# A residual added by an accumulating DMA instead of GpSimd additions, in an attention and FFN layer

### Which function is being tuned?

```python
def _layernorm(x, axis=-1, eps=1e-05):
    m = jnp.mean(x, axis=axis, keepdims=True)
    v = jnp.var(x, axis=axis, keepdims=True)
    return (x - m) / jnp.sqrt(v + eps)

def _L0_xattn_ref(q, k, v, start_pos, mask):
    ...
    scores = jnp.einsum('bsgrd,btgd->bgrst', xq, xk) / math.sqrt(HEAD_DIM)
    scores = scores + mask
    probs = jax.nn.softmax(scores.astype(jnp.float32), axis=-1).astype(q.dtype)
    out = jnp.einsum('bgrst,btgd->bsgrd', probs, xv)
    return out.reshape(b, s, N_HEADS * HEAD_DIM)

def _L0_ffn_ref(x, A, B, Wr, br):
    ...
    router_logits = jnp.einsum('bsd,hd->bsh', x, Wr) + br
    scores = H * jax.nn.softmax(router_logits, axis=-1)
    low = jnp.einsum('bsd,hrd->bshr', x, A)
    out = jnp.einsum('bshr,hor,bsh->bso', low, B, scores)
    return SCALING * out

x = x + _L0_xattn_ref(_layernorm(x, axis=-1), ctx_1024, ctx_1024, 0, mask_SxS2_ff0)
x = x + _L0_ffn_ref(_layernorm(x, axis=-1), L0_ffn_A, L0_ffn_B, L0_ffn_Wr, L0_ffn_br)
```

### What does the change do?

The residual of a tile is added by one DMA from DRAM, issued by GpSimd, that accumulates the 1 MB of x onto `x1` in SBUF; before, four GpSimd additions took it from `x_in`. The transposes of `x1` and the statistics of the second norm wait for the whole transfer and no longer for a quarter. A buffer of `x_in` is free once the first norm has been applied. The slot tables of all five engines are laid out anew: BN2 0 and XT 0 stand in slot 13 of the next tile, RES in slot 7 of that tile, LOW, the router, LT and FIN in the tile after it.

```diff
--- before.py
+++ after.py
@@ -41,92 +41,92 @@
 PE_SLOTS = [
     ["SCORES", "TURN", "VALUES"],
     ["SCORES", "TURN", "VALUES"],
-    [(-2, "LT", 0), (-1, "XT", 0), "SCORES", "TURN", "VALUES"],
-    ["SCORES", (-1, "XT", 1), "TURN", "VALUES"],
-    ["SCORES", (-2, "FIN", 0), "TURN", "VALUES"],
-    ["SCORES", (-2, "FIN", 1), "TURN", "VALUES"],
+    [(-2, "LOW", 0), "SCORES", "TURN", "VALUES"],
     ["SCORES", "TURN", "VALUES"],
-    ["SCORES", "TURN", "VALUES", (2, "KALL", 0)],
-    ["SCORES", (-2, "FIN", 2), (-2, "FIN", 3), "TURN", "VALUES", (-1, "XT", 2)],
-    ["SCORES", (-1, "XT", 3), "TURN", "VALUES"],
-    ["SCORES", "TURN", "VALUES", (-1, "LOW", 0)],
+    ["SCORES", "TURN", "VALUES", (-2, "LOW", 1)],
+    ["SCORES", (2, "KALL", 0), "TURN", "VALUES"],
     ["SCORES", "TURN", "VALUES"],
     ["SCORES", "TURN", "VALUES"],
     ["SCORES", "TURN", "VALUES"],
-    ["SCORES", (-1, "LOW", 1), "TURN", "VALUES"],
+    ["SCORES", "TURN", (-2, "LT", 0), "VALUES", (-2, "FIN", 0)],
+    [(-2, "FIN", 1), "SCORES", "TURN", "VALUES"],
+    [(-2, "FIN", 2), "SCORES", "TURN", "VALUES"],
+    ["SCORES", "TURN", (-2, "FIN", 3), "VALUES", (-1, "XT", 0)],
+    ["SCORES", "TURN", (-1, "XT", 1), "VALUES", (-1, "XT", 2)],
     ["SCORES", "TURN", "VALUES"],
+    ["SCORES", "TURN", "VALUES", (-1, "XT", 3)],
 ]
 DVE_SLOTS = [
-    [(-1, "NORM", 4), (-2, "R", 4), "MASK0", "MASK1", (-2, "R", 5), (-1, "REC", 5)],
-    ["MASK0", (2, "BN1", 0), "MASK1"],
-    ["MASK0", "MASK1", (-1, "BN2", 1)],
-    ["MASK0", "MASK1", (-1, "NORM", 5), (2, "BN1", 1), (-1, "REC", 6)],
-    ["MASK0", "MASK1", (-2, "FIN", 0), (-1, "NORM", 6)],
-    ["MASK0", "MASK1"],
-    [(2, "KMAX", 0), (1, "DUP", 0), (-2, "FIN", 1), "MASK0", "MASK1", (-1, "REC", 7)],
-    [(2, "BN1", 2), (2, "KOP", 0), "MASK0", "MASK1", (-1, "NORM", 7)],
-    [(2, "KOP", 1), (0, "REC", 0), (2, "BN1", 3), (-2, "FIN", 2), "MASK0", (2, "AG1", 0), (-2, "FIN", 3), "MASK1"],
-    [(2, "KOP", 2), (2, "KOP", 3), (0, "NORM", 0), "MASK0", "MASK1", (2, "KOP", 4), (0, "REC", 1)],
-    [(2, "KOP", 5), (2, "KOP", 6), (1, "DUP", 1), "MASK0", (2, "KOP", 7), "MASK1"],
-    [(-1, "BN2", 2), (2, "KOP", 8), (2, "KV", 0), "MASK0", (0, "NORM", 1), "MASK1"],
-    [(0, "REC", 2), "MASK0", "MASK1"],
-    ["MASK0", (-1, "BN2", 3), "MASK1", (-1, "AG2", 0), (0, "NORM", 2), (0, "REC", 3)],
-    ["MASK0", (0, "BN2", 0), (-1, "R", 0), "MASK1", (-1, "R", 1)],
-    [(0, "NORM", 3), "MASK0", (-1, "R", 2), "MASK1", (2, "KV", 1), (0, "REC", 4), (-1, "R", 3)],
+    [(-2, "BN2", 1), (-2, "BN2", 2), "MASK0", (-1, "NORM", 4), "MASK1", (1, "DUP", 0), (-2, "BN2", 3)],
+    [(-1, "REC", 5), "MASK0", "MASK1", (-2, "AG2", 0), (2, "BN1", 0)],
+    [(-1, "NORM", 5), "MASK0", "MASK1", (-1, "REC", 6), (2, "BN1", 1)],
+    ["MASK0", "MASK1", (-1, "NORM", 6)],
+    ["MASK0", (2, "KMAX", 0), "MASK1", (2, "BN1", 2), (-2, "R", 0)],
+    [(-2, "R", 1), "MASK0", (-1, "REC", 7), "MASK1", (-2, "R", 2)],
+    ["MASK0", (-1, "NORM", 7), "MASK1", (-2, "R", 3), (2, "KOP", 0), (-2, "R", 4)],
+    ["MASK0", "MASK1", (2, "KOP", 1), (-2, "R", 5)],
+    [(2, "BN1", 3), (0, "REC", 0), "MASK0", "MASK1", (2, "KOP", 2), (0, "NORM", 0)],
+    ["MASK0", (-2, "FIN", 0), "MASK1", (2, "KOP", 3), (2, "AG1", 0)],
+    [(2, "KOP", 4), (2, "KOP", 5), (0, "REC", 1), "MASK0", (2, "KOP", 6), "MASK1"],
+    [(1, "DUP", 1), (-2, "FIN", 1), (2, "KOP", 7), "MASK0", (0, "NORM", 1), (-2, "FIN", 2), "MASK1", (0, "REC", 2)],
+    ["MASK0", (-2, "FIN", 3), "MASK1"],
+    ["MASK0", (0, "NORM", 2), (-1, "BN2", 0), (0, "REC", 3), "MASK1", (2, "KOP", 8)],
+    ["MASK0", "MASK1", (2, "KV", 0)],
+    [(0, "NORM", 3), (2, "KV", 1), "MASK0", "MASK1", (0, "REC", 4)],
 ]
 ACT_SLOTS = [
-    ["EXP", "SHIFT", (-2, "LT", 0)],
-    ["EXP", (-1, "XT", 0), "SHIFT"],
     ["EXP", "SHIFT"],
-    ["EXP", "SHIFT", (-1, "XT", 1)],
-    ["EXP", "SHIFT"],
-    ["EXP", "SHIFT", (1, "XN1", 1)],
+    [(1, "XN1", 0), "EXP", "SHIFT"],
+    [(1, "QH", 0), "EXP", "SHIFT"],
+    [(1, "XN1", 1), "EXP", "SHIFT"],
     ["EXP", "SHIFT"],
     ["EXP", "SHIFT"],
-    ["EXP", (-1, "XT", 2), "SHIFT"],
-    [(-1, "XT", 3), "EXP", (1, "QH", 1), "SHIFT"],
+    [(-2, "REXP", 0), "EXP", "SHIFT"],
+    ["EXP", "SHIFT"],
+    ["EXP", (-2, "LT", 0), "SHIFT"],
     ["EXP", "SHIFT"],
     ["EXP", "SHIFT"],
+    [(1, "QH", 1), "EXP", "SHIFT"],
+    ["EXP", "SHIFT", (-1, "XT", 0)],
     ["EXP", "SHIFT"],
-    ["EXP", "SHIFT"],
-    [(2, "XN1", 0), "EXP", "SHIFT"],
-    ["EXP", (-1, "REXP", 0), "SHIFT", (2, "QH", 0)],
+    [(-1, "XT", 1), (-1, "XT", 2), "EXP", "SHIFT"],
+    ["EXP", "SHIFT", (-1, "XT", 3)],
 ]
 POOL_SLOTS = [
+    ["REST", (1, "VL", 0)],
     ["REST"],
     ["REST"],
-    [(1, "QL", 0), (1, "VL", 0), "REST"],
+    ["REST", (-2, "LN2", 0), (1, "QL", 0)],
+    ["REST"],
+    ["REST", (1, "VL", 1)],
+    ["REST"],
+    ["REST", (-1, "RES", 0)],
     ["REST", (1, "QL", 1)],
-    ["REST"],
-    [(1, "VL", 1), "REST"],
-    ["REST"],
-    [(-1, "RES", 2), (-1, "RES", 3), "REST"],
     ["REST", (2, "LN1", 0)],
     ["REST"],
-    ["REST", (1, "QL", 2)],
-    ["REST", (1, "QL", 3), (0, "RES", 0)],
-    ["REST", (-1, "LN2", 0)],
     ["REST"],
     ["REST"],
-    ["REST", (0, "RES", 1)],
+    ["REST"],
+    ["REST", (1, "QL", 2)],
+    [(1, "QL", 3), "REST"],
 ]
 SP_SLOTS = [
-    [(1, "KT", 2)],
+    [(3, "X", 0)],
     [],
     [],
-    [(1, "KT", 3)],
-    [(1, "QT", 1)],
+    [(3, "CTX", 0)],
+    [(1, "QT", 2)],
+    [],
+    [],
+    [],
     [(-3, "OUT", 0)],
     [],
-    [],
-    [(3, "X", 0), (3, "CTX", 0)],
-    [(1, "QT", 2)],
-    [(1, "QT", 3)],
-    [],
-    [(2, "QT", 0), (2, "KT", 0)],
-    [],
-    [(2, "KT", 1)],
-    [],
+    [(2, "KT", 0)],
+    [(2, "KT", 1), (1, "QT", 3)],
+    [(2, "QT", 0)],
+    [(2, "KT", 2)],
+    [(2, "KT", 3)],
+    [(2, "QT", 1)],
 ]
 OF_BATCH = ("KT", "KMAX", "KOP", "KV", "DUP", "KALL", "VL", "CTX")
 
@@ -254,7 +254,7 @@
         pv_done = sem("pv_done")
         recip_ready = sem("recip_ready")
         normed = sem("normed")
-        added = sem("added")
+        added = [sem(f"added{i}") for i in range(2)]
         stats_done = [sem("stats1_done"), sem("stats2_done")]
         gathered = [sem("gathered1"), sem("gathered2")]
         ln_var_ready = [sem("ln1_var_ready"), sem("ln2_var_ready")]
@@ -291,7 +291,7 @@
         @block.sync
         def _(sp):
             def load_x(t):
-                wait_for(sp, added, NCH * (t - 3))
+                wait_for(sp, normalised, 2 * (t - 3))
                 sp.dma_start(x_in[t % 4][:], x[t * P:(t + 1) * P, :]).then_inc(x_loaded[t % 4], 16)
 
             def load_ctx(b):
@@ -412,7 +412,7 @@
                 pe.transpose(b[:, 0:P], ctx_max[:].to_broadcast([P, P]), ident32[:]).then_inc(ctx_max_spread, 1)
 
             def x1_turn(b, t, part):
-                pe.wait_ge(added, NCH * t + part + 1)
+                pe.wait_ge(added[t % 2], 16 * (t // 2 + 1))
                 for c in range(4):
                     at = (4 * part + c) * P
                     last = pe.transpose(b[:, c * P:(c + 1) * P], x1[t % 4][:, at:at + P], ident32[:])
@@ -514,7 +514,7 @@
             def stats(t, c, which):
                 src = (x_in, x1)[which][t % 4]
                 if which:
-                    dve.wait_ge(added, NCH * t + c + 1)
+                    dve.wait_ge(added[t % 2], 16 * (t // 2 + 1))
                 elif c == 0:
                     dve.wait_ge(x_loaded[t % 4], 16 * (t // 4 + 1))
                 if c == 0:
@@ -752,11 +752,9 @@
                 pool.tensor_tensor(q_split[:, hs, 1, :], xn1[:].rearrange("p (h d) -> p h d", h=NH)[:, hs, :],
                                    q_split[:, hs, 0, :], ALU.subtract).then_inc(ql_done, 1)
 
-            def residual(t, c):
-                pool.wait_ge(normed, NG * t + 2 * c + 2)
-                cols = slice(c * CH, (c + 1) * CH)
-                pool.tensor_tensor(x1[t % 4][:, cols], x1[t % 4][:, cols], x_in[t % 4][:, cols],
-                                   ALU.add).then_inc(added, 1)
+            def residual(t):
+                pool.wait_ge(normed, NG * (t + 1))
+                pool.dma_start(x1[t % 4][:], x[t * P:(t + 1) * P, :], accum_op=ALU.add).then_inc(added[t % 2], 16)
 
             def ln_root(t, which):
                 mean, var = (ln_mv[which][t % 2][:, i:i + 1] for i in range(2))
@@ -784,7 +782,7 @@
                 if task == "QL":
                     q_low(t, part)
                 elif task == "RES":
-                    residual(t, part)
+                    residual(t)
                 elif task == "LN1":
                     ln_root(t, 0)
                 elif task == "LN2":
```

### What does the profiler show before the change?

How to read it: one execution, slowest core, us unless ns; L and a number is a source line. 1 busy time by engine, 2 the same in 40 slices (tenths; PEclk the granted TensorE clock), 3 DMA queues, 4 the chain that set the end, 5 groups by cost and what they waited for, 6 DMA issues and landing times.

```text
span 1035.8 us, 33871 instructions
## 1 busy us (share of the span) xinstructions
PE 962.7 (93%) x12112; PEld 839.9 (81%) x12112; DVE 923.4 (89%) x3460; ACT 933.6 (90%) x1889; POOL 934.5 (90%) x967
## 2 busy tenths in 40 slices
PE   0889999999999999999999999999999999999996
PEld 0778888888888888888887888888888888888884
DVE  4789989999898999989899898999989899998774
ACT  2799999999999999999998999999999999999982
POOL 3599998999999898999999999899999989899872
PEclk9999999999999999999999999999999999999999
DMA  9536373563927537374662927446383653825312
GB/s 281 128 55 126 70 183 114 101 187 53 215 73 159 139 70 217 53 180 99 152 152 41 211 73 177 121 100 188 52 215 73 159 139 53 230 50 111 114 43 82
DMA packets 219638, 130.45 MB, mean 126 GB/s; under 512 B 206289, under 2 KB 206545, under 8 KB 211153
## 3 DMA queue, kind: packets, MB, share of 16 engines
q1 hardware_dynamic: 219472, 128.29, 51.7%
HBM read 44.37 MB, written 33.55 MB: 75 GB/s over the span
## 4 chain that ended last, share of the span: by engine, by line
PE 76%; DVE 11%; POOL 4%; ACT 4%; issue 3%; DMA 1%; SPq 0%; DVEq 0%; ACTq 0%
PE t_bank L373 18%; PE m_bank L436 11%; PE m_bank L425 9%; PE s_bank L364 9%; PE s_bank L365 9%; PE o_bank L391 5%; PE m_bank L418 5%; PE o_bank L393 5%; PE o_bank L392 5%; ACT scores L682 2%; POOL probs_low L746 2%; DVE v_high L610 2%; DVE scores L494 2%; DVE mask_scaled L601 1%; DVE routed L555 1%
## 5 line engine op out<-in xcount | busy, mean ns | idle before, releaser
L746 POOL TENSOR_TENSOR probs_low<-probs 128x512 f16<-128x512 f32 x512 | 535.4, 1062 | 26.2 <-ACT probs L675 25.3
L682 ACT ACTIVATE scores<-scores,neg_max 128x256 f32<-128x256 f32 x1024 | 464.3, 508 | 0.0
L494 DVE CUSTOM_DVE_ANT_0 scores<-s_bank,mask_scaled 128x256 f32<-128x256 f32 x1024 | 399.3, 413 | 61.1 <-PE s_bank L365 55.9
L675 ACT ACTIVATE probs<-t_bank,exp_scale 128x512 f32<-128x512 f32 x512 | 351.7, 687 | 45.4 <-PE t_bank L373 44.3
L373 PE MATMUL t_bank<-ident,scores 128*128 128x128 f32 x2048 | 311.2, 275 | 4.5 <-ACT scores L682 2.1
L373 PEld LDWEIGHTS t_bank<-ident,scores 128*128 128x128 f32 x2048 | 239.4, 141 | 72.2 <-issue 47.2
L364 PE MATMUL s_bank<-kT,qT 128*128 128x256 f16 x1024 | 252.0, 273 | 21.2 <-DMA kT<-k_twice 18.6
L365 PE MATMUL s_bank<-kT,qT 128*128 128x256 f16 x1024 | 251.9, 273 | 0.0
L391 PE MATMUL o_bank<-v_high,probs 128*128 128x65 f16 x2048 | 237.6, 194 | 6.0 <-DVE x L510 3.3
L392 PE MATMUL o_bank<-v_low,probs 128*128 128x64 f16 x2048 | 238.3, 193 | 0.0
L393 PE MATMUL o_bank<-v_high,probs_low 128*128 128x65 f16 x2048 | 237.9, 193 | 0.0
(11 more groups left out here) (56 smaller groups left out, 1173.0 us busy)
## 6 DMA issues: line engine op xcount, KB each, us to landing
x_in<-in_x SPq DMA_DIRECT2D x32, 1024.0 KB, 6.1
out<-x SPq DMA_DIRECT2D x32, 1024.0 KB, 4.9
ctx_in<-in_ctx SPq DMA_DIRECT2D x16, 512.0 KB, 8.9
qT<-q_split SPq DMA_TRANSPOSE x128, 3.2
b_sb<-in_wb SPq DMA_DIRECT2D x1, 1024.0 KB, 8.5
kT<-k_twice SPq DMA_TRANSPOSE x64, 3.3
mask_in<-in_mask SPq DMA_DIRECT2D x1, 256.0 KB, 6.1
w_sb<-in_wr SPq DMA_DIRECT2D x1, 64.0 KB, 12.7
```

The costliest lines, as they stand in the source:

```text
L494: dve.tensor_tensor_reduce(scores_sb[n % 4][:, r, :], s_bank[n % 2][:, r * SEQ:(r + 1) * SEQ], mask_scaled[t // TPB % 2][:, t % TPB, :], - ...
L675: act.activation(probs[n % RING][:].rearrange("p c r s -> p (c r s)"), t_bank[n % 2][:], ACT.Exp, scale=exp_scale[:, t // TPB % 2:t // TPB ...
L682: last = act.activation(s, s, ACT.Identity, bias=neg_max[:, n % 4, r:r + 1], scale=-1.0)
L746: pool.tensor_tensor(probs_low[n % RING][:].rearrange("p c r s -> p (c r s)"), p, p.bitcast(BF16)[:, 1::2], ALU.subtract).then_inc(rest_re ...
```

### What were the times without the change?

| | |
|---|---|
| time, median of 3 runs (lowest to highest) | 1040.85 us (1038.11 to 1041.52) |
| profiled execution: its own time, and its span | 1037.61 us, 1035.8 us |
| busy share of the span: TensorE, VectorE, ScalarE, GpSimd | 93%, 89%, 90%, 90% |
| granted TensorE clock, mean | 1.0 of full speed |
| share of the DMA engines' time in the queue of SyncE | 51.7% |
| chain that ended last, by engine | TensorE 76%, VectorE 11%, GpSimd 4%, ScalarE 4%, issue 3%, DMA 1% |

### What was predicted before the run?

The prediction took TensorE as the bound, only just, with every engine nearly full. It summed 1041 - 22 (routed wait) + 5 (late landings) + 6 (end) = 1030 us, range 1010 to 1062.

### Did it help?

New time over old: 1.042, so slower.

The changed kernel takes 1085.26 us (median of 6 runs, 1074.1 to 1090.95) against 1039.01 us: slower by some 46 us. The ratio of the means is 1.042 with a 95% interval of 1.037 to 1.047; it leaves out the longest run, 1090.95 us, as a slow one. The profiled execution after is the quickest of the six, 1074.1 us with a span of 1072.3 us.

What follows compares the result with a forecast made beforehand.

Steps and rivals of the forecast that it cites:

- TensorE sets the pace, and GpSimd's 169 us are worth nothing by themselves: Steady part: TensorE 97% busy; taking 169 us of additions off GpSimd counts nothing directly, as remainders come at ScalarE's pace.
- VectorE and ScalarE do the same work as before, so nothing is to be counted for them: VectorE and ScalarE, 93% and 95% busy between 80 and 900 us: same work as before, no time counted.
- a late slot on any engine is passed on: Steady part: every in-order engine is nearly full, 93 to 97% busy, so any late slot is passed on.
- The wait for the routed values goes, minus 22 us: TensorE's 24.7 us wait before transposing routed low-rank values goes almost wholly, with four slots after the router instead of two: minus 22 us.
- The landing takes about 9 us, fits into 11 us of slots, and costs 5 us where it is late: Accumulating DMA, steady part: estimated 9 us landing mostly fits slots 7 to 13, about 11 us; late ones add 5 us.
- half as much again: Landing estimate: reading SBUF and adding makes the 6.1 us plain load of the same 1 MB take 9 us.
- At the end the landing adds 6 us: Last tile: nothing hides the 9 us landing, which replaces two additions of 1.3 us on its path: plus 6 us.
- The way to a slower kernel, 1080 us by late landings: Landing some 13 us, by late issue or shared DMA engines; TensorE and VectorE stand 2 us in most tiles; slower: 0.33.

### Why was the prediction wrong?

The main cause: the new slot tables, not the DMA. They put the second norm's statistics, the scaling of mask and values and the doubling of the keys one behind the other on VectorE, in slots 13 to 15 of every even tile and slot 0 of the odd one. Between them the masks come late, and TensorE, which needs a masked bank to write the next scores, stands 37.2 us where it stood 1.3 us before. With the longest of these waits its granted clock also fell to half, for 3.4 us at a time: in a run near the median, an estimate from the mean clocks (0.981 after, 0.996 to 1.0 before) puts some 20 us of its time down to half clock, and 4 us at most before. Three VectorE entries moved to slots with less to do (the doubling of the keys, the scaling of the mask, one of the two scalings of the values) took the kernel from 1085.3 to 1041.3 us and that wait to 0.4 us, everything else left alone. With the DMA and the residual taken out, but the tables kept, it still took 1079.9 us.

Point by point:

- **TensorE sets the pace, and GpSimd's 169 us are worth nothing by themselves.** Right. GpSimd is busy 76% of the span after the change, not 90%, and waits 179.6 us for ScalarE's exponentials.
- **VectorE and ScalarE do the same work as before, so nothing is to be counted for them.** This is the step that failed. The instructions are the same 3,460 on VectorE, and it was even less busy, 902 us and not 923. But the forecast also said that a late slot on any engine is passed on, and yet priced the new tables by one wait that they remove. The slot by slot load of VectorE was not added up. Done from the trace, VectorE is busy 11.9 us in the four slots from 13 to 0 at the turn to the odd tile; before the change it was 9.2 us in the same four, and a mean four slots take 7.7 us. Behind this pile TensorE waits for masks three times, 2.6 us in a pair of tiles, and the pair takes 1.8 us more. Only two banks of scores stand between TensorE and VectorE; that TensorE, the busiest engine, cannot make the idle time good later is argued and was not tried by itself. Nor is the sum over four slots the whole measure: the fullest four before held 9.8 us (slots 8 to 11 of the even tile) and no wait for masks stood behind them, while with only the doubling of the keys moved no four slots held more than 9.6 us and TensorE still waited 21.9 us.
- **The wait for the routed values goes, minus 22 us.** The wait did go, from 24.7 to 4.2 us, but not by a distance of four slots in place of two: in both tables the transpose stands two slots behind the router's last step (slot 2 behind slot 0, now slot 9 behind slot 7), now later within its slot. It started 0.15 us behind the routed values in every tile before, and starts about 1.4 us behind them now, except in the last two tiles. The gain was mis-sized: with VectorE's pile removed the pair of tiles takes 61.18 us and not 61.48, and the last mask starts 7.5 us earlier than before the change (1000.6 against 1008.1), not 22. TensorE then waits 14.7 us for ScalarE's shifted scores, which cost it 2.1 us before, so part of the removed wait came back as another one. ScalarE's table was laid out anew as well, and what that costs was not tried by itself.
- **The landing takes about 9 us, fits into 11 us of slots, and costs 5 us where it is late.** The size was right: it took 8.6 us in the median, and was waited for 3.2 us in the whole program, 1.8 of them at the end. But no row stood behind "half as much again" over the plain load, so the closeness of 9 us is luck. And there was less room than forecast: the first transpose of `x1` stands at the end of slot 12, not in slot 13 as the section on the change has it, and starts 9.7 us after the issue in nearly every tile, 1.1 us behind the median landing.
- **At the end the landing adds 6 us.** The size was wrong and so was the reason: the end grew by 11.0 us, from 27.7 to 38.7. Without any residual it still takes 36.2 us, and 1.5 of these 2.5 us are a spell of half clock in the last expansion (5.38 us against 3.88), so the landing accounts for some 1 us, and for up to 2.5 had the clock been whole. Something does hide it: TensorE expands the tile before while the transfer runs, and waits for it 1.3 us. Of the other 10 us, two such spells make some 3, and the remaining 7 or so are order, an estimate from these figures: the low-rank product of the last tile but one, which ended at 1006.0 us before the change, ahead of the last mask, now stands behind it, and the chain runs through two feed-forward parts in a row.
- **The way to a slower kernel, 1080 us by late landings.** The time was nearly that, by luck; the mechanism was not. There are three waits for a landing, and without the landing the time is within some 5 us of the same.

Not settled: why the four GpSimd additions, under the same new tables, gave shorter single waits for masks (0.8 us at most instead of 1.5), one spell of half clock in the steady part, and so 1068.9 us. The two copies that double the keys took 0.41 and 1.34 us there instead of 1.3 and 1.26, and slot 0 was 3.35 us long instead of 4.17, from its first mask to that of slot 1. In the trace the first copy began there 0.07 us before a GpSimd operation ended, and in the changed kernel just as one of 1.03 us began; that this is the reason was not tried by itself.

### What carries over to other kernels?

When a change re-lays a schedule, add up the work of each engine slot by slot, in the new order, and look for runs of slots above the mean period; equal sums over a tile say nothing. Such a run shows where to look; what it costs is read from the waits of the engine that sets the pace. Judge a new transfer and the new order that came with it apart: a version without the transfer takes one run and showed here that the transfer was at most some 5 of 46 us. A transfer on the chain that ended last can still cost little, if the engine behind it has other work meanwhile: here 8 us of landing cost 1 to 2.5 us. And a wait that is taken away from a pipeline with every engine near 90% can give back far less than its length: here 7.5 us of 20, with the pile removed.

### What did the runs show of the hardware?

An accumulating DMA of 1 MB from DRAM onto SBUF landed in 8.0 to 9.7 us (median 8.6), where the plain load of the same bytes took 6.6 us beside it; its issue held GpSimd for 0.9 us, and the transposing DMAs landed in 3.5 us instead of 3.2.

The two copies that double the high fp16 part of the keys (DUP 0, from `v_high`) took 2.5 us together, while the like copies of the low part (DUP 1, from `v_low`) took 0.42 us each in the median (the changed kernel, ns, least, median and most):

```profile
L625 DVE COPY k_twice<-v_high x32: 418/1259/1319, 12.8 to 946.8; 128x1024 f16<-128x1024 f16 x32
L625 DVE COPY k_twice<-v_low x32: 406/418/1501, 17.9 to 964.8; 128x1024 f16<-128x1024 f16 x32
```

In the trace a long copy ends about 0.28 us after a GpSimd operation over 128 x 512 elements that was running when it began (operation over at 0.98 us, copy at 1.26 us), and the short ones run beside GpSimd's small operations of one column. By the Trainium skill, "SBUF — State Buffer", section "Who interferes with whom", VectorE's copies can take a port pair that it shares with GpSimd, and whoever comes second waits until the other is done; these durations agree with that. So a copy's price in a slot depends on what GpSimd has in the same slot.
